# Unread bf16 products ahead of the score transposes in three more passes of a graph network

### What does this kernel compute?

```python
# GAT (twice, with a relu between: GAT1, GAT2); 4 heads
h = (x @ W).reshape(n, H, C)
e = leaky_relu(sum(h * a_src)[src] + sum(h * a_dst)[dst], 0.2)
m = segment_max(e, dst); e = exp(e - m[dst]); z = segment_sum(e, dst)
out = segment_sum(e / z[dst] * h[src], dst)
# GCN: no softmax
agg = segment_sum(norm[src] * (h @ W)[src] * edge_weight, dst)
# GATv2: 4 heads
msg = xl[src] + xr[dst] + edge_attr @ We
score = einsum(leaky_relu(msg, 0.2), att); softmax over dst; sum of alpha * xl[src]
# attention (ATTN): 8 heads
score = sum(q[src] * k[dst]); softmax over src; out = segment_sum(attn * v[dst], src) @ Wo.T
```

### Which lines change?

`keep_clock` is called in every group of all four softmax passes. In GAT1 and GAT2 it issues 8 products into `b_feat`, in ATTN 10 into `b_oht`; in GATv2 it stays at 10 into `b_oht`.

```diff
-                        if q == GATV2 and path is NARROW:
-                            keep_clock(b_oht, 10)
+                        if path is NARROW:
+                            keep_clock(b_feat if q in (GAT1, GAT2) else b_oht, 8 if q in (GAT1, GAT2) else 10)
                         turn_scores(gr)
                         turn_ends(gr)
```

### Where does the old version spend its time?

The page is one execution under the profiler, slowest core; times in us unless marked ns, Lnnn a source line. Parts: engine busy times, 40 slices in busy tenths (PEclk is TensorE's granted clock), DMA queues, the critical chain, the costliest instruction groups (busy, mean ns, idle before and its releaser), DMA issues. The chain is left out here.

```text
span 3015.2 us, 57877 instructions
## 1 busy us (share of the span) xinstructions
PE 2197.9 (73%) x15547; PEld 1875.1 (62%) x15573; DVE 1565.9 (52%) x4901; ACT 673.8 (22%) x2153; POOL 2074.6 (69%) x2142
## 2 busy tenths in 40 slices
PE   2777787848777876677777766888888647766777
PEld 2666666736666665566666655677676536655666
DVE  5444444334444445222222258877877567777775
ACT  3212222122212221222222222433434420000000
POOL 3777777477777775677777737777777157777772
PEclk7555555555555555555555566777777565555555
DMA  3222222122222220434433323343333055555552
GB/s 119 56 55 54 54 54 54 35 54 55 54 54 54 54 54 24 124 121 124 122 119 120 117 85 107 116 120 112 117 118 110 4 170 158 153 153 157 153 154 68
DMA packets 189880, 285.33 MB, mean 95 GB/s; under 512 B 78814, under 2 KB 117341, under 8 KB 189548
## 3 DMA queue, kind: packets, MB, share of 16 engines
q0 software_dynamic: 73216, 165.41, 20.1%
q1 hardware_dynamic: 101196, 96.69, 10.4%
q10 hardware_dynamic: 15392, 22.38, 2.4%
HBM read 245.88 MB, written 38.38 MB: 94 GB/s over the span
## 5 line engine op out<-in xcount | busy, mean ns | idle before, releaser
L677 POOL DMA_INDIRECT gathered_rows<-gather_table,src_index x2080 | 1997.8, 960 | 706.8 <-issue 616.8
L875 PE MATMUL bank<-one_hot,messages 128*128 128x42 f32 x3328 | 746.4, 400 | 29.8 <-DVE messages L1641 11.7
L875 PEld LDWEIGHTS bank<-one_hot,messages 128*128 128x128 f32 x3328 | 694.9, 309 | 74.7 <-DVE acc L1661 38.9
L879 PE MATMUL bank<-one_hot,weights_and_max 128*9 128x42 f32 x3328 | 290.2, 261 | 0.0
L1246 ACT ACTIVATE chunk_weights<-diff 64x129 f32<-64x129 f32 (+1 forms) x104 | 32.5, 312 | 1078.7 <-DVE diff L1787 1078.7
L983 PEld LDWEIGHTS bank<-one_hot,gathered_rows 128*128 128x128 f32 x832 | 186.1, 329 | 113.3 <-issue 85.6
L1710 DVE TENSOR_TENSOR scores_sum<-bank,gathered_rows 128x64 f32<-128x64 f32 x52 | 13.3, 256 | 464.4 <-DMA gathered_rows<-gather_table,src_index 459.6
L983 PE MATMUL bank<-one_hot,gathered_rows 128*128 128x42 f32 x832 | 197.3, 417 | 73.8 <-DMA gathered_rows<-gather_table,src_index 71.2
L1641 DVE TENSOR_TENSOR messages<-gathered_rows,bank 128x512 f32<-128x512 f32 x364 | 236.6, 673 | 26.1 <-ACT weights_and_max L1250 24.1
L891 PE MATMUL bank<-constants,scores 128*64 128x128 f32 (+1 forms) x104 | 39.3, 378 | 263.0 <-DVE scores L1698 147.4
L879 PEld LDWEIGHTS bank<-one_hot,weights_and_max 128*9 128x9 f32 x3328 | 209.0, 122 | 32.5
(11 more groups left out here) (220 smaller groups left out, 3188.2 us busy)
## 6 DMA issues: line engine op xcount, KB each, us to landing
gathered_rows<-gather_table,src_index POOLq DMA_INDIRECT x2080
one_hot<-one_hots_kept SPq DMA_DIRECT2D x52, 336.0 KB
edge_attr_ring<-in_edge_attr_dram SPq DMA_DIRECT2D x26, 512.0 KB
one_hot_t<-one_hots_t_kept_bf SPq DMA_DIRECT2D x312, 42.0 KB
one_hots_t_kept<-edge_features ACTq DMA_DIRECT2D x104, 84.0 KB
one_hots_kept<-one_hot ACTq DMA_DIRECT2D x26, 336.0 KB, 2.5
one_hot_t<-in_edge_attr_t_dram SPq DMA_DIRECT2D x52, 128.0 KB
edge_attr_ring<-in_edge_attr_t_dram SPq DMA_DIRECT2D x52, 128.0 KB, 2.6
```

Source lines behind the costliest of these rows:

```text
L677: g.indirect_dma_start(vring[:, par * GT + k, 0:ROWF[q]], None, gtab[q][:, :], bass.IndirectOffsetOnAxis(ap=idx_all[:, gr * GT + k:gr * GT ...
L875: mm(sums_of(path, u, j, ZR)[0], msg[:, u % 2, j, :], ones[j], start=j == 0 or path is WIDE, stop=j == QT - 1 or path is WIDE)
L879: last = mm(sums_of(path, u, j, ZR)[1], wm[:, gr.par, k, :], ones[j], start=j == 0 or path is WIDE, stop=j == QT - 1 or path is WIDE)
```

### How fast was the old version?

| what | value |
|---|---|
| median of 3 runs | 3018.27 us (3017.4 to 3019.18) |
| the profiled execution's own time | 3016.99 us |
| its span | 3015.2 us |
| TensorE matmul busy | 2197.9 us (73%) |
| VectorE busy | 1565.9 us (52%) |
| ScalarE busy | 673.8 us (22%) |
| GpSimd busy | 2074.6 us (69%) |
| gathers (GpSimd, L677) | 2080, 960 ns each, 1997.8 us in all |
| granted TensorE clock, 300 to 600 us (GAT1) | 0.50 |
| granted TensorE clock, 1900 to 2200 us (GATv2) | 0.75 |
| granted TensorE clock, 2600 to 2900 us (ATTN) | 0.50 |

### What happened to the run time?

Change in run time: +1.6%.

The kernel got slower: 3067.24 us median (3065.86 to 3069.74, 4 runs), against 3018.72 us (3017.4 to 3019.93, 4 runs) of the kernel before on the same chip. The ratio is 1.0163, 95% interval 1.0151 to 1.0176. The profiled span is 3064.0 us, 48.8 us longer than before.

A forecast was written before the change was run, and what follows sets the result against it. GpSimd's gathers were taken to set the pace, so the passes keep their length; only three tails behind the last gather win about 1 us each, less some for the products. Sum 0 to -3 us: 3017 us, range 3008 to 3035.

The forecast's parts named there:

- 1.9 us to spare per group in GAT1, 3.8 us in attention: TensorE's idle time just ahead of each group's score transpose: 26.1/14 = 1.9 us in GAT1, 87.6/23 = 3.8 us in attention.
- a round of 18.2 us becomes 21.9 us: TensorE's round without idle time, 20.1 - 1.9 = 18.2 us, was to be 21.9 us with half-clock products, longer than the gathers.
- the 2.10 us that I doubled: Time of nine products at full clock, 0.23 us each; at most twice that was estimated at the half clock.
- gives back up to 1.8 us: In TensorE's round, products that run fast at the raised clock were to give up to 1.8 us.
- give back 2 to 2.5 us: With the clock up, two aggregation batches and the small transposes were to give back some 2 to 2.5 us.
- about 4 us hoped for: Gains per TensorE round: up to 1.8 us from fast products, some 2 to 2.5 us from aggregation batches and transposes.
- the fast batch of GATv2: Price used for raised-clock work: eight aggregation products falling from 1.93 to about 1.0 us.
- buffers absorb most of it: If the clock fails to rise in a fifth of the groups, buffers absorb most of 1.8 us per group.
- The strongest rival of the prediction: Clock rises in few groups; TensorE limits GAT1 and GAT2, 1.8 us in 52 groups, about 3112 us; slower by over 0.2%: 0.20.

### Why was the prediction wrong?

The forecast was no change, 3017 us in a range of 3008 to 3035; 3067.24 us were measured. **The main cause is that the unread products took more of TensorE's in-order round in GAT1 and GAT2 than was idle in it, because they ran wholly or in good part at the half clock.** A round here is the time from one group's score transpose to the next one's, for 16 gathers of GpSimd. The round grew from 20.13 to 20.93 us and became longer than the 16 gathers that had set the pace; 0.8 us in each of 25 rounds is 20 us a pass, and the first gather of the next pass came 22 to 24 us later, since some 2 us more were lost at each of the two ends of GAT1. With 4 products in place of 8 in these two passes the loss was gone (3019.45 us against 3019.1), and with 14 narrow f32 products, 6 us of TensorE time, the round was 24.1 us and the time 205 us longer.

- *"GpSimd's gathers set the pace in all three touched passes, and TensorE has 1.9 us to spare per group in GAT1, 3.8 us in attention."* Right. Four products used most of the spare time of GAT1 and cost nothing. In attention the round stayed at 19.86 us, and with the products in attention alone the kernel took 3018.32 us against 3019.1.
- *"At the half clock 8 products cost up to 3.7 us; a round of 18.2 us becomes 21.9 us."* The mechanism was right, the size slightly high: the 2.10 us that I doubled count the last product to the end of its record, and the work behind it starts earlier than that. Seven products at the half clock show the same, 3.19 us or 0.46 us each, while their starts are 0.43 us apart; so 8 take 3.4 us. With 8 unread f32 products of 42 columns in their place, which also take 3.4 us and beside which the clock stayed at 0.50, the round was 21.55 us and the kernel took 3093.45 us against 3021.35. The Trainium skill, "TensorE: Matmul & The Clock Gate", section "Wait — 56ns, not 53.3ns?", gives 426.7 ns from start to start for 512 columns at 1.2 GHz. The trace agrees: in the kernel after, weight loads of the products in GAT1 start at 409.91, 410.34, 410.76 and 411.19 us.
- *"The clock is up after the products in most groups; they run fast, which gives back up to 1.8 us, and two aggregation batches and the transposes behind them give back 2 to 2.5 us."* This step failed. The clock did rise in about five groups of six, but late in the products or behind them (in one group 0.50 up to 411 us of a run of products from 409.5 to 412.15 us), and it was at 0.50 again from 415 us on. There seven of the eight products took 2.40 us in place of 3.19, the first batch 1.45 us in place of 1.93, the second still 1.93. Of about 4 us hoped for, 0.6 us a round came back in the mean (20.93 us against 21.55 us in the run whose clock never rose), and 1.1 us in the best rounds (20.41 us). I had taken the fast batch of GATv2 as the price, where the clock had risen ahead of the products, on other work: there they start at 2013.14 us, and the windows of the kernel before at the end of this section have the clock up from within 2009 to 2010 us. The Trainium skill, "TensorE: Matmul & The Clock Gate", section "Part 1: The HAM clock gate (the "warmup" mystery)", says that the slow clock is the default and activity lifts it only after a while. The traces agree: in GAT1 the products that were to lift it ran slow themselves, seven in 3.19 us where the clock did not rise.
- *"If the clock fails to rise in a fifth of the groups, buffers absorb most of it."* Wrong as a comfort. Even the shortest rounds of the repeating pattern, 20.41 us, are longer than 20.13 us, so a lag is never made up; GpSimd came to wait for messages, 17.2 us in 14 groups. The strongest rival of the prediction, TensorE's round becoming the limit, was the case; its time of 3112 us was too high, because it took 0.46 us for a product that holds TensorE 0.43 us (with 8 f32 products of the same length, at the half clock, the loss was 72.1 us and not 94), and because a third of the cost is paid back by the clock.

That TensorE's round simply adds up rests on its order: the score transpose cannot pass the products. The Trainium skill, "PSUM — Partial Sum Buffer", section "Engine vs sequencer instructions", says that matmuls start and complete in program order, and no trace here shows otherwise. With 6.0 us of unread products the round was 24.10 us, and 20.13 us less some 2.0 us of idle time plus 6.0 us is 24.1 us.

GATv2 in the kernel before: window, its length, busy us of PE, PEld, DVE, ACT and POOL, then the granted clock, the DMA share and GB/s.

```profile
2008.00:2009.00 1.00, 1.00 (x7) 1.00 (x7) 1.00 (x3) 0.00 (x0) 0.70 (x2) 0.50 0.69 198
2009.00:2010.00 1.00, 1.00 (x10) 1.00 (x9) 1.00 (x3) 0.00 (x0) 0.85 (x1) 0.82 0.64 169
2010.00:2011.00 1.00, 1.00 (x14) 0.88 (x14) 0.96 (x3) 0.30 (x2) 0.85 (x1) 1.00 0.62 196
```

### What carries over to other kernels?

Before giving TensorE work that only feeds the clock, write down its round in each stage at the half clock, with the new work in it, and compare it with the pace of the stage: in GAT1 what exceeded the idle time counted in full, in every round, and a gain from the clock may be set against it only from the rows of this same stage. In a stage that a DMA queue or another engine paces, as attention was here, a faster TensorE won nothing although the clock rose (0.50 to 0.60 granted, first gather to the end 576.4 to 578.0 us), so the best outcome was no change and only the other side was open. Count the idle time of the whole round: in attention the products took more than the wait right behind them, and a later wait took up the rest. A stage in which the clock has already risen on other work (here GATv2) gives no prices for its neighbours.

### What did the runs show that was not expected?

- With six products in GAT1 and GAT2 the clock rose more often than with eight. With 6 the trace of GAT1 has a rise in 25 of 26 groups and a mean of 0.59 (300 to 550 us), with 8 a mean of 0.56 (300 to 600 us) and every sixth group without. In both, neighbouring rises are about 20.5 us apart. The rounds are 20.39 and 20.93 us. Why the longer run misses the rise more often was not tried and stays open.
- An f32 product of 42 columns occupies TensorE at the half clock for 0.43 us, as long as a bf16 product of 512 columns: 14 of them leave 28 records in 6.20 us. With 8 or 14 of them per group the granted clock stayed at 0.50 through GAT1, where 8 wide products had 21 rises.
- The idle time ahead of the transpose could be filled nearly to the last: with four products TensorE waited only 0.7 us for the scores in 12 groups of GAT1, and the ratio of the times was 1.0003 (0.9993 to 1.0012).
- In the kernel after, the rounds of GAT1 differ for another reason too. A round that began with the clock up took 21.52 us and one at 0.50 throughout 21.40 us; TensorE's wait for `one_hot` was 0.69 us in the first and 0.27 us in the second. With 8 f32 products and no rise the rounds alternate too, about 21.45 and 21.9 us. What holds `one_hot` back in every second round was not tried.
